# Second sweep of a two-layer adaLN block: the biased copy of the first norm made on GpSimd, and the last step's sums moved up

## The edit

ScalarE no longer makes `o1b` from the transpose in PSUM. GpSimd makes it from `o1T` in SBUF by adding a column `b2col` (the lowered b2 alone, where `be12` held it together with be1), after its addition into `x2` and ahead of its part of the second norm. The bank of the transpose is therefore free once `o1T` is written. ScalarE waits for the `o1b` of the batch before it writes `o1T` anew. In the last step with an e (no d), the sum of chunk q comes in slot q + 2 instead of slots 6 to 11; chunks 8 and 9 stay where they were.

```diff
+        DOWN_END = {q + 2: (q,) for q in range(LAST[0])}
...
             if slot == NORM5:
-                orderD += [("turn5", FEED, o1_bias, 1)]
+                orderD += [("turn5", FEED, L5.out, 1)]
...
                 act.wait_ge(b2_col, 1)
-                act.activation(be1s[:, :], banks[4][:, 1:2], ACT.Identity, scale=-1.0, bias=be1).then_inc(be12_ok, 1)
-                act.wait_ge(be12_ok, 1)
-                act.activation(be12[:, :], banks[4][:, 0:1], ACT.Identity, bias=be1s[:, 0:1]).then_inc(be12_ok, 1)
-                act.wait_ge(be12_ok, 2)
+                act.activation(b2neg[:, :], banks[4][:, 1:2], ACT.Copy, scale=-1.0).then_inc(b2col_ok, 1)
+                act.wait_ge(b2col_ok, 1)
+                act.activation(b2col[:, :], banks[4][:, 0:1], ACT.Identity, bias=b2neg[:, 0:1]).then_inc(b2col_ok, 1)
+                act.wait_ge(b2col_ok, 2)
...
                     act.wait_ge(*o1_low(d, 0))
+                    act.wait_ge(*o1_bias(d, 0))
                     act.activation(o1T[:, :], bankD("turn5")[:, :], ACT.Identity, scale=g1, bias=be1)\
                        .then_inc(L5.out.sem, 1)
                     act.wait_ge(*L5.out(d, 1))
                     act.activation(o1h[:, :], o1T[:, :], ACT.Copy).then_inc(o1_high.sem, 1)
-                    act.activation(o1b[:, :], bankD("turn5")[:, :], ACT.Identity, scale=g1, bias=be12[:, 0:1])\
-                       .then_inc(o1_bias.sem, 1)
...
                         pool.tensor_tensor(x2[:, :, :], x2[:, :, :], mid(gbe[:, :], J), ALU.add).then_inc(t6b.sem, 1)
+                        pool.wait_ge(*L5.out(d, 1))
+                        pool.wait_ge(*w2ps(d, 0))
+                        pool.wait_ge(b2col_ok, 2)
+                        hold(pool, passed)
+                        pool.tensor_scalar(o1b[:, :], o1T[:, :], b2col[:, 0:1], None, ALU.add).then_inc(o1_bias.sem, 1)
                         norm_pool(pool, L6, half, d, passed)
...
                         if e is not None:
-                            for q in DOWN.get(slot, ()):
+                            for q in (DOWN if d is not None else DOWN_END).get(slot, ()):
                                 down(q, e, d)
```

More of the change, by code:

```diff
@@ L1367, in sweep_two @@
         nb1 = sb("nb1", [P, FC])
-        be12 = sb("be12", [P, 1])
+        b2col = sb("b2col", [P, 1])
         o1b = sb("o1b", [P, T])
@@ L1372, in sweep_two @@
         b1p = sb("b1p", [P, FC])
-        be1s = sb("be1s", [P, 1])
+        b2neg = sb("b2neg", [P, 1])
         ee = sb("ee", [P, 2, T])
@@ L1398, in sweep_two @@
         ob = sb("ob", [P, J, D])
-        w_in, init, nmx_ok, passed, w_high, w_low, b2_col, be12_ok = (
-            sem(n) for n in ("w2_in", "init2", "nmx_ok", "passed2", "w_high", "w_low", "b2_col", "be12_ok"))
+        w_in, init, nmx_ok, passed, w_high, w_low, b2_col, b2col_ok = (
+            sem(n) for n in ("w2_in", "init2", "nmx_ok", "passed2", "w_high", "w_low", "b2_col", "b2col_ok"))
         h3_in, kv_in, x2_in, gab_in, gab2_in, res_out = (
```

## What the kernel has to compute

```python
def encoder(x, ...):
    ...
    out1 = layernorm(x + attn_out) * ln1_g + ln1_b
    h = elu(out1 @ W1 + b1)
    ffn_out = h @ W2 + b2
    return layernorm(out1 + ffn_out) * ln2_g + ln2_b

def ffn(x, ...):
    shared = (silu(x @ sfc1.T) * (x @ sfc2.T)) @ sfc3.T
    top_w, top_idx = top_k(x @ gate_w.T, 2)
    dispatch = scatter(softmax(top_w), top_idx)          # (T, 16)
    h = silu(einsum('td,ehd->teh', x, w1))
    return einsum('teh,te,edh->td', h, dispatch, w2) + shared
```

## The kernel as it stood

| | |
|---|---|
| median of 3 runs | 3294.29 us (3291.46 to 3297.09) |
| the profiled execution's own time | 3293.24 us |
| its span | 3291.4 us |
| TensorE matmul busy | 2785.7 us (85%) |
| VectorE busy | 2622.6 us (80%) |
| ScalarE busy | 2332.8 us (71%) |
| GpSimd busy | 1012.4 us (31%) |
| second sweep, 2213.5 to 3214.0 us | TensorE 919.64, ScalarE 835.02, VectorE 675.17, GpSimd 156.21 us busy of 1000.5 |

### One profiled run, no edit

How to read it: one execution, slowest core, us unless ns; L and a number is a source line. 1 busy time by engine, 2 the same in 40 slices (tenths; PEclk the granted TensorE clock), 3 DMA queues, 4 the chain that set the end, 5 groups by cost and what they waited for, 6 DMA issues and landing times. The chain is left out here.

```text
span 3291.4 us, 53328 instructions
## 1 busy us (share of the span) xinstructions
PE 2785.7 (85%) x15826; PEld 2095.0 (64%) x15826; DVE 2622.6 (80%) x4418; ACT 2332.8 (71%) x5115; POOL 1012.4 (31%) x684
## 2 busy tenths in 40 slices
PE   3487898888898888888888898789999989999997
PEld 1164665665565565566566565568888877888875
DVE  4999999999999999999999962466666666666663
ACT  4566686676777767768668654468888888888873
POOL 1554344344344444434434320011111111111111
PEclk6588999999999999999999899899999999999998
DMA  2000000000000000000000001000000000000000
GB/s 113 8 4 15 18 4 21 18 3 21 18 11 13 18 21 3 21 18 3 21 18 0 19 19 62 33 15 19 18 28 18 18 25 18 18 18 28 18 9 15
DMA packets 49779, 64.41 MB, mean 20 GB/s; under 512 B 3584, under 2 KB 36416, under 8 KB 49184
## 3 DMA queue, kind: packets, MB, share of 16 engines
q1 hardware_dynamic: 47392, 54.93, 5.2%
q10 hardware_dynamic: 2304, 8.46, 0.6%
HBM read 41.78 MB, written 21.60 MB: 19 GB/s over the span
## 5 line engine op out<-in xcount | busy, mean ns | idle before, releaser
L800 POOL TENSOR_TENSOR acc<-acc,shared 128x1024 f32<-128x1024 f32 x256 | 610.7, 2386 | 881.1 <-DVE shared L1127 805.0
L1127 DVE TENSOR_TENSOR_SCAN shared<-shared 128x1024 f32<-128x1024 f32 x256 | 600.0, 2344 | 16.6 <-issue 7.1
L944 PEld LDWEIGHTS bank<-one_sb,hid 128*128 128x128 f32 x4096 | 478.8, 192 | 30.5 <-issue 17.4
L944 PE MATMUL bank<-one_sb,hid 128*128 128x128 f32 x4096 | 481.5, 275 | 14.7 <-ACT hid L663 14.7
L891 PE MATMUL bank<-S,pick_sb 96*128 96x512 bf16 x512 | 210.6, 417 | 230.4 <-DVE shared L1139 117.7
L163 POOL TENSOR_SCALAR n_ve<-n_mv 128x4 f32<-128x4 f32 x96 | 57.8, 602 | 1113.2 <-DVE n_mv L141 1113.2
L631 ACT ACTIVATE shared<-shared,aneg 128x512 f32<-128x512 f32 (+1 forms) x512 | 342.3, 725 | 61.9 <-DVE shared L1127 46.3
L1139 DVE TENSOR_TENSOR shared<-shared,bank 128x1024 f32<-128x1024 f32 x256 | 312.5, 1221 | 15.4 <-POOL acc L800 4.5
L891 PEld LDWEIGHTS bank<-S,pick_sb 96*128 96x128 bf16 x512 | 50.6, 99 | 426.6 <-DVE shared L1139 179.2
L1120 DVE TENSOR_TENSOR shared<-shared,bank 128x1024 f32<-128x1024 f32 x256 | 308.9, 1207 | 0.4 <-PE bank L891 0.3
L663 ACT ACTIVATE hid<-banks,one_sb 128x512 f32<-128x512 f32 x304 | 209.2, 694 | 110.8 <-PE bank L944 68.6
(11 more groups left out here) (278 smaller groups left out, 7025.0 us busy)
## 6 DMA issues: line engine op xcount, KB each, us to landing
kv_dram<-Gs ACTq DMA_DIRECT2D x16, 516.5 KB, 3.2
kvl<-kv_dram SPq DMA_DIRECT2D x16, 516.5 KB, 3.6
xs<-in_x SPq DMA_DIRECT2D x16, 256.0 KB, 2.9
x<-in_x SPq DMA_DIRECT2D x16, 256.0 KB, 3.0
x_dram<-x SPq DMA_DIRECT2D x16, 256.0 KB, 2.1
h_dram<-hT SPq DMA_DIRECT2D x16, 256.0 KB, 2.0
h<-h_dram SPq DMA_DIRECT2D x16, 256.0 KB, 2.7
x2s<-x_dram SPq DMA_DIRECT2D x16, 256.0 KB, 2.6
```

Of the source, the lines that this page charges most:

```text
L800: pool.tensor_tensor(acc[:, :, :], acc[:, :, :], zz[:, k % 2, :, :], ALU.add)\
L944: last = pe.matmul(bank1(f"down{e}")[:, j * D:(j + 1) * D], hid[:, e % 2, f, j * P:(j + 1) * P], w2[:, e, f, :], start=(f == 0), stop=(f = ...
L1127: dve.tensor_tensor_scan(h[:, :, :].rearrange("p g t -> p (g t)"), dec[:, k % 2, :, :].rearrange("p g t -> p (g t)"), u[:, :, :].rearrange ...
```

## A guess before measuring

TensorE was taken as busy 92% of the second sweep, idle where ScalarE and VectorE hold it up. Gains 8.4 + 1.5 + 2.5 = 12.4 us, so 3294.3 - 12.4 = 3281.9 us, range 3276 to 3288.

## Timing with the edit

About level: a run takes 0.4% less time than it did.

The changed kernel took 3281.85 us (median of 6 runs, 3279.86 to 3283.15) against 3293.85 us (median of 6, 3291.46 to 3297.09): a ratio of 0.996, 95% interval 0.995 to 0.997. That is 12.0 us less; the interval of the ratio allows 9.9 to 16.5 us. The profiled execution's span is 3280.1 us, against 3291.4 before.

What follows compares the result with a forecast made beforehand.

Steps and rivals of the forecast that it cites:

- The full steps: Slots 1 and 2: square starts 0.76 us earlier, TensorE's wait shrinks about 0.68 us; 14 x 0.60 = 8.4 us gained.
- GpSimd beside VectorE: In each full step, 0.08 us allowed for GpSimd's new addition disturbing VectorE.
- The strongest way to end slower: GpSimd's addition stretches VectorE's chain by its whole 1.27 us, costing 8 us: 3300 us; chance of slower 0.04.
- GpSimd's own time: GpSimd's new addition costs at most about 1.27 us and is done 10 us before its reader starts.
- The first and last feed steps: First and last feed steps, with idle time and the transpose bank freed sooner, give about 1.5 us together.
- The sums at the end: Last step: one 0.9 us sum per chunk fills TensorE's waits between chunks; 2.5 us gained.
- The tail behind the last chunk: Last step, behind the last factor: 1.4 us shorter, as the last sum must still wait for its product.
- The last chunk itself: Last step: the last factor comes 1.1 us earlier, as later slots that held two sums shrink.
- The pitch of the chunks: Last step: chunks 1.65 us apart grow to about 1.85 us where one sum fills each wait.

## Afterwards

### Why the prediction was right, and which term of it was off

**What made the kernel faster.** The main cause is ScalarE's time in slots 1 and 2 of each step: the biased copy stood in its queue ahead of an operation that TensorE and VectorE both waited for. Without the copy, that operation, the square of the next attention slot (`qsqb`), started 0.54 us after the start of the operation ahead of the copy (the rounded high half `o1h`) instead of 1.21 us, and the wait of TensorE's transposes for it fell from 0.83 to 0.16 us. A step went from 72.21 to 71.54 us. With GpSimd's copy alone, and the sums as before, the step is 71.53 us and the kernel took 3284.15 us beside 3292.95 us for the kernel before; with the last step's sums moved up and nothing else it took 3292.57 us.

**The full steps: the forecast was 0.60 us a step, measured 0.67.** The mechanism was as forecast: the square starts earlier, VectorE's run moves with it, and TensorE keeps the shift to the end of the step. The prediction let the square start 0.76 us earlier, by the copy's whole time, and TensorE's wait for it shrink by 0.68; both were 0.67. Successive operations of ScalarE overlap: the copy starts at 2641.35 and lasts 0.76 us, and the square starts at 2642.02, 0.09 us before its end, so the copy held up the queue for 0.67 us only. The Trainium skill ("ScalarE: Activation LUTs", section "What ACT_TABLE_LOAD costs") says that ScalarE operations back to back overlap by about 93 ns; the trace agrees, with 0.09 us. The forecast fell short by the 0.08 us that it took off for GpSimd.

**GpSimd beside VectorE: it was there, and it was off the path.** The prediction took off 0.08 us a step, for GpSimd's new addition disturbing VectorE. The disturbance was larger, 0.18 us a step on average: a small VectorE operation beside the addition went from 0.17 to 0.31 us in the step that was read (0.22 to 0.56 us over the steps), and the first feed product waited 0.80 instead of 0.66 us for the low half, which VectorE makes behind it. But TensorE's next wait for VectorE, for its exponent, was shorter by as much (0.48 instead of 0.62 us): the product that waits for it started 12.37 us after ScalarE's write of the first norm (`o1T`) in the kernel before and 11.70 us after it in the changed one, 0.67 us sooner in spite of the delay. Only in the one step where VectorE lost 0.39 us was the step longer, 71.66 us beside 71.51 to 71.54. Taking off nothing would have been nearer. The strongest way to end slower, VectorE stretched by GpSimd's whole 1.27 us, did not come about: it lost 0.39 us at most. Nor did GpSimd's own time count: with the addition done twice the step stayed at 71.54 us and the kernel took 3280.32 us beside 3295.52 us for the kernel before.

**GpSimd's own time was underrated, without harm.** It was put at 1.27 us at most, from the two-source addition of the same size. It took 1.58 us, and the tile was ready 9.1 us ahead of its reader instead of the 10 us forecast.

**The early release of the transpose's bank is not a cause in a full step.** With the copy kept on ScalarE but reading the SBUF tile, so that the bank is free as early as in the change, the transposes still waited 0.77 us for the square, and the step was 72.10 us beside 72.21. Of that tenth, 0.06 us come from the copy itself, which is shorter from SBUF (0.71 us instead of 0.76).

**The first and last feed steps: 1.5 us together was forecast; what can be told is about 1.0.** These are the steps with the first and the last batch in the feed-forward, where less other work runs beside it. From the first `o1T` to the second it took 63.66 us before and 63.03 after, 0.6 less. For the last feed step the times themselves can't be compared: from gated product to gated product it took 52.40 us before, 50.96 after, and 50.70 with the sums alone, although the copy was on ScalarE there, at mean clocks of 0.77, 0.83 and 0.87 of full speed. These are mixtures of the full 2.4 GHz and of the lower level of 1.2 GHz, and the level changed in different places without a change in the work: behind TensorE's wait for the copy (0.87 us) the clock was 0.50 from 3214.9 to 3219.0 us in the kernel before and its 128x512 products took 0.63 us, while behind the same wait (0.85 us) in the kernel with the sums alone it was 1.00 from 3214.5 to 3219.0 us and most of them took 0.39. From the start of `o1T` to the hidden product of chunk 2, a part that TensorE ran at the full clock in both (0.39 to 0.50 us a product), the kernel with the sums alone took 7.41 us and the changed one 6.99 us: 0.4 us. With the copy left on ScalarE and only the bank freed early it took 7.20 us, so here, unlike in a full step, the early release gives about half.

**The sums at the end: 2.5 us was forecast, 1.3 measured; this is the term that was mis-sized.** In the last step that has a batch in the mixture, each chunk's sum was moved between the chunks. The prediction had two parts. The tail behind the last chunk was to be 1.4 us shorter, and it was 1.2: from the start of the last chunk's hidden product to the final gated product it took 4.78 us before and 3.57 us after. The last chunk itself was to start 1.1 us earlier, and it started no earlier: from chunk 1 to chunk 9 it took 16.27 us before and 16.22 after. The pitch of the chunks was rightly put at 1.85 us (1.83 measured) for chunks 3 to 7, where TensorE's own work set it. But chunk 2 came 2.31 us behind chunk 1, whose factor takes three calls and not one, and chunks 8 and 9 came at 2.36 and 2.40 us. So chunks 2 to 5 lost 1.2 us together, and chunks 7 and 9, which had followed two sums each, gained 1.2. Chunk 8 stood at 2.36 us in the kernel before too, with 0.28 us of waiting for VectorE's product: the pitch of 1.65 us had been read from chunks 4 and 5 alone. The two PSUM banks are handed out in a fixed order that counts the entries of the feed-forward too. In the last step those are not used, but they still shift the order by one, so that the hidden product of chunk 8 falls into the bank of chunk 7's factor and must wait for VectorE's product instead of ScalarE's silu; chunk 9 likewise, and chunk 1 as well. With hidden products and factors in a bank of their own each, all else as changed, the last two pitches were 1.84 and 1.83 us, chunk 1 followed chunk 0 by 1.63 instead of 2.48 us, and the last stretch took 20.20 instead of 21.99 us.

**The sum.** 13 steps at 0.67 us are 8.7, the step behind them (67.33 to 66.82 us between two `o1T`) gives 0.5, the first 0.6, the last feed step 0.4, and the sums 1.3: 11.5 us, against 12.0 measured between the medians. The forecast was 12.4 us. The steps gave more than forecast (9.2 us for 8.4), and the edges and the sums less (1.0 for 1.5 and 1.3 for 2.5). That 3281.9 us was forecast and 3281.85 measured is luck in its last digits: the errors partly cancel, the base had come down from 3294.3 to 3293.85 us with more runs, and the interval of the gain is 6.6 us wide.

### What to carry to other kernels

Before moving an operation off an engine, look for the next operation in that engine's queue and for who waits for it: a gain of the queue's spacing (0.67 us here, less than the duration of 0.76) comes through in every step if the engines behind it only follow, and where the work goes mattered little here, as the reader came much later (9.1 us) and the engine that it held up, VectorE, had room for a delay of about 0.25 us. Before taking one pitch for a row of chunks, read every start of it. Where buffers are handed out in a fixed round, write down for each chunk which earlier use it follows; here the entries that the last step skips turned a short wait into one 0.5 us longer. An edge of the program that takes part once is worth about a microsecond, which shows in the trace, not in medians that spread over 3 us or more.

### What the runs showed of the hardware that was not expected

GpSimd's addition of a column of scalars to 128x512 f32 takes 1.58 us, while its copy of the same size takes 0.61 us and its addition of two such tiles 1.27 us; one source less did not make it cheaper. The Trainium skill ("GPSIMD Engine Reference", section "4.1 Engine selection") calls operations with one input roughly line-rate; for this form the measured time is 2.6 times that of the copy, and the measurement decides.

The small VectorE operation beside it, which takes two SBUF tiles, lost between 0.05 and 0.39 us, as it came later or sooner behind the start of the addition: in all 13 steps in which they met it ended 0.70 to 0.74 us after that start, though the addition's record went on for another 0.9 us. VectorE's low half, with two SBUF inputs as well, ran beside the end of the addition and took its usual 0.68 us. It goes the other way too: where the second of two additions started while the low half ran, it took 1.91 to 1.92 us in 13 cases, and where it did not, 1.57. The Trainium skill ("SBUF — State Buffer", section "SBUF: two separate sides") says that of a GpSimd operation and a VectorE one with two SBUF inputs the first to start keeps the shared port for its whole instruction. The waiting is there in both directions, but VectorE's operation was through 0.74 us after the start of the addition at the latest, and not behind its 1.58 us; the measurement decides.
